# Attention scores as two 64-row products per head, and the mask inside the maximum instruction

**Trace summary.** The page is one execution under the profiler, slowest core; times in us unless marked ns, Lnnn a source line. Parts: engine busy times, 40 slices in busy tenths (PEclk is TensorE's granted clock), DMA queues, the critical chain, the costliest instruction groups (busy, mean ns, idle before and its releaser), DMA issues.

```text
span 613.3 us, 10902 instructions
## 1 busy us (share of the span) xinstructions
PE 546.7 (89%) x3566; PEld 411.2 (67%) x3566; DVE 447.9 (73%) x1061; ACT 305.9 (50%) x907; POOL 265.8 (43%) x352
## 2 busy tenths in 40 slices
PE   1899889777999999577998899999999998899996
PEld 1677767456888875355666687877787877685554
DVE  4799994596584446979868985899668787456764
ACT  2711223401343434356877677776786656425552
POOL 3778872134555514377437733585323432000000
PEclk9999999885999999789999999999999999999999
DMA  7991101905677663011001100014000000000111
GB/s 234 338 310 56 35 27 54 247 0 145 184 209 210 185 119 112 18 34 31 6 2 36 35 1 1 19 35 137 20 1 2 1 1 2 1 1 9 35 35 60
DMA packets 40205, 45.84 MB, mean 75 GB/s; under 512 B 11470, under 2 KB 33304, under 8 KB 40152
## 3 DMA queue, kind: packets, MB, share of 16 engines
q1 hardware_dynamic: 29176, 28.11, 15.7%
q0 software_dynamic: 3792, 10.36, 7.0%
q10 hardware_dynamic: 7184, 6.69, 3.2%
HBM read 32.67 MB, written 12.48 MB: 74 GB/s over the span
## 4 chain that ended last, share of the span: by engine, by line
PE 56%; DVE 25%; ACT 8%; issue 7%; POOL 2%; DMA 2%; DVEq 0%; SPq 0%; ACTq 0%; POOLq 0%
PE PS L765 7%; PE PS L868 5%; PE PS L944 5%; PE PS L637 5%; ACT WE L566 4%; PE PS L839 4%; DVE WE L1413 3%; PE PS L783 3%; PE PS L958 3%; DVE R L1519 2%; DVE X L1398 2%; PE PS L848 2%; PE PS L859 2%; PE PS L656 2%; PE PS L752 2%
## 5 line engine op out<-in xcount | busy, mean ns | idle before, releaser
L566 ACT ACTIVATE WE<-PS,R 128x128 f32<-128x128 f32 x256 | 89.9, 381 | 12.3 <-DVE R L1519 12.2
L1151 POOL TENSOR_TENSOR WE<-WE 64x512 f32<-64x512 f32 x32 | 43.3, 1352 | 118.5 <-issue 93.6
L839 PEld LDWEIGHTS PS<-AR,WE 128*128 128x128 f32 x512 | 68.4, 194 | 3.5 <-issue 1.3
L839 PE MATMUL PS<-AR,WE 128*128 128x128 f32 x512 | 68.4, 277 | 0.0
L637 PE MATMUL PS<-AR 128*128 128x336 f32 (+1 forms) x192 | 51.6, 420 | 17.8 <-DMA AR<-Z 13.3
L558 ACT ACTIVATE WE<-PS 128x1024 f32<-128x1024 f32 x32 | 32.8, 1024 | 61.0 <-PE PS L848 58.2
L1115 POOL DMA_INDIRECT XN<-Xn,tok x47 | 44.7, 951 | 39.8 <-PE PS L752 32.1
L566 ACT ACTIVATION_READ_ACCUMULATOR WE<-PS,R 128x1 f32 x256 | 56.5, 221 | 0.0
L637 PEld LDWEIGHTS PS<-AR 128*128 128x128 f32 x192 | 36.3, 196 | 29.5 <-issue 20.2
L765 PE MATMUL PS<-WE,XN 128*128 x188 | 51.9, 400 | 1.2 <-issue 0.5
L1081 POOL TENSOR_TENSOR AR<-CT 128x224 f32<-128x224 f32 (+6 forms) x105 | 47.3, 487 | 11.6 <-PE PS L637 11.6
(11 more groups left out here) (206 smaller groups left out, 1231.0 us busy)
## 6 DMA issues: line engine op xcount, KB each, us to landing
YG<-XN ACTq DMA_DIRECT2D x47, 128.0 KB, 3.5
X<-in_x SPq DMA_DIRECT2D x4, 512.0 KB, 6.0
AR<-Z SPq DMA_DIRECT2D x4, 512.0 KB, 9.9
WE<-in_Wd SPq DMA_DIRECT2D x1, 2048.0 KB, 13.3
Xn<-XN SPq DMA_DIRECT2D x16, 128.0 KB, 1.7
AR<-in_Wo SPq DMA_DIRECT2D x1, 2048.0 KB, 11.3
Xm<-X SPq DMA_DIRECT2D x32, 64.0 KB
X<-Xm SPq DMA_DIRECT2D x8, 256.0 KB, 3.7
```

Source lines behind the costliest of these rows:

```text
L566: ins = nc.scalar.activation(P[:, u % 2, i, :], bank(a)[:, b * 128:(b + 1) * 128], ACT.Exp, bias=nm[:, u % 2, i:i + 1], accum_out=rs[:, u ...
L839: ins = mm(bank(a)[:, b * 128:(b + 1) * 128], Q[:, u % 2, a, b * 128:(b + 1) * 128], keys[:, 4 * g + b, :], start=False, stop=(b == 3))
L1151: tt(Q[64:128, u % 2, 0, :], ra[64:128, u % 2, :], rbm[64:128, u % 2, :], ALU.add).then_inc(s.q_r, 1)
```

**Starting point.**

- median of 3 runs: 617.39 us (616.78 to 620.57)
- the profiled execution's own time: 615.21 us
- its span in the profile: 613.3 us
- TensorE busy: 546.7 us (89% of the span)
- VectorE busy: 447.9 us (73%)
- ScalarE busy: 305.9 us (50%)
- GpSimd busy: 265.8 us (43%)
- score products (L839), 512 records: 68.4 us busy
- row maxima (L1519), 64: 40.9 us busy, 679 ns each
- exponentials (L566), 256: 89.9 us busy, and 56.5 us to read their sums
- adds of the rotation (L1151, L1153), 32 each: 43.3 and 42.9 us busy

**Reference program.**

```python
q_rope = _rope(q_rope, lq)
k_rope = _rope(k_rope, lk)
scale = 1.0 / np.sqrt(HD + R).astype(np.float32)
scores = (jnp.einsum('bhqd,bkhd->bhqk', q_nope, k_nope) + jnp.einsum('bhqr,bkr->bhqk', q_rope, k_rope)) * scale
k_ids = jnp.arange(lk)[None, None, :]
qs = seg_id[:, :, None]
good = (k_ids <= qs) & (k_ids >= qs - LOOKBACK)
scores = jnp.where(good[:, None, :, :], scores, NEG)
attn = jax.nn.softmax(scores, axis=-1)
out = jnp.einsum('bhqk,bkhd->bqhd', attn, v).reshape(b, lq, H * HD)
return out @ W_o
```

**Modification.** Each score is made as two products over 64 rows that add up in PSUM: the plain part first, then the rotated part. The products of the two heads of a pair alternate between rows 0 to 63 and rows 64 to 127 of the array, one head's scores in bank 0 and the other's in bank 1. The projected queries are copied by one ScalarE instruction of 128 partitions instead of two of 64, and the rotation is summed by one GpSimd instruction of 128 partitions instead of two of 64; the weight of the rotated queries keeps its heads in order for that. The two mask products into the banks (a bf16 identity times the mask) are gone. VectorE's two row maxima of 128x512 become eight tensor_tensor_reduce instructions of 128x128: each adds the mask to a score, negates it, writes it to SBUF and takes the minimum. The exponential then reads that SBUF tile and overwrites it, with scale -1. The scores of the next step wait for the maxima instead of the exponentials.

```diff
--- before.py
+++ after.py
@@ -141,7 +141,8 @@
         blkf = small2[:, 32:64].rearrange("p (v t) -> p v t", v=2)
         SP4 = R2[:, 1024:1536].rearrange("p (v n) -> p v n", v=4)
 
-        Q = WE[:, 0:2048].rearrange("p (u h n) -> p u h n", u=2, h=2)
+        Qn = WE[:, 0:1024].rearrange("p (u n) -> p u n", u=2)
+        Qr = WE[:, 1024:2048].rearrange("p (u n) -> p u n", u=2)
         P = WE[:, 2048:4096].rearrange("p (u i k) -> p u i k", u=2, i=8)
         PT = WE[:, 4096:6144].rearrange("p (u i k) -> p u i k", u=2, i=8)
         ra = WE[:, 6144:7168].rearrange("p (u n) -> p u n", u=2)
@@ -515,8 +516,7 @@
                 act.wait_ge(s.proj_n, u + 1)
                 if u >= 2:
                     act.wait_ge(s.s_ready, 2 * u - 2)
-                nc.scalar.activation(Q[0:64, u % 2, 0, :], bank(2)[0:64, :], ACT.Copy)
-                nc.scalar.activation(Q[64:128, u % 2, 1, :], bank(2)[64:128, :], ACT.Copy).then_inc(s.q_n, 1)
+                nc.scalar.activation(Qn[:, u % 2, :], bank(2), ACT.Copy).then_inc(s.q_n, 1)
 
 
             act.wait_ge(s.ab_w, 8 * 16)
@@ -557,13 +557,11 @@
                         act.wait_ge(s.pv_ready, u - 2)
                     nc.scalar.activation(PT[:, (u - 1) % 2], bank(5, 2).rearrange("p a (i q) -> p (a i) q", i=4), ACT.Copy).then_inc(s.pt_sb, 1)
                 if u < 32:
-                    if u >= 2:
-                        act.wait_ge(s.p_xp, u - 1)
                     for a in range(2):
                         act.wait_ge(s.max_ready, 2 * u + a + 1)
                         for b in range(4):
                             i = 4 * a + b
-                            ins = nc.scalar.activation(P[:, u % 2, i, :], bank(a)[:, b * 128:(b + 1) * 128], ACT.Exp,
+                            ins = nc.scalar.activation(P[:, u % 2, i, :], P[:, u % 2, i, :], ACT.Exp, scale=-1.0,
                                                        bias=nm[:, u % 2, i:i + 1], accum_out=rs[:, u % 2, i:i + 1])
                         ins.then_inc(s.exp_done, 1)
                 if u + 2 < 32:
@@ -830,15 +828,18 @@
             def scores(u):
                 g = u // 8
                 pe.wait_ge(s.q_n, u + 1)
-                for a, keys in enumerate((K01, K10)):
-                    pe.wait_ge(s.q_r, 2 * u + a + 1)
-                    if u >= 1:
-                        pe.wait_ge(s.exp_done, 2 * u - 1 + a)
-                    mm(bank(a), identb, maskb[:, 4 * g:4 * g + 4, :].rearrange("p b k -> p (b k)"), start=True, stop=False)
+                for part, q in enumerate((Qn, Qr)):
+                    if part == 0 and u >= 1:
+                        pe.wait_ge(s.max_ready, 2 * u)
+                    if part == 1:
+                        pe.wait_ge(s.q_r, u + 1)
                     for b in range(4):
-                        ins = mm(bank(a)[:, b * 128:(b + 1) * 128], Q[:, u % 2, a, b * 128:(b + 1) * 128], keys[:, 4 * g + b, :],
-                                 start=False, stop=(b == 3))
-                    ins.then_inc(s.s_ready, 1)
+                        for lo in (0, 64):
+                            a = lo // 64
+                            ins = mm(bank(a)[:, b * 128:(b + 1) * 128], q[lo:lo + 64, u % 2, b * 128:(b + 1) * 128],
+                                     (K01, K10)[a ^ part][lo:lo + 64, 4 * g + b, :], start=(part == 0 and b == 0), stop=(part == 1 and b == 3))
+                            if part == 1 and b == 3:
+                                ins.then_inc(s.s_ready, 1)
 
             def transpose_probs(u):
                 pe.wait_ge(s.p_norm, u + 1)
@@ -966,7 +967,6 @@
             pe.wait_ge(s.qr_w, 16)
             project(0)
             project(1)
-            pe.wait_ge(s.mask, 4)
             pe.wait_ge(s.kr_sb, 1)
             pe.wait_ge(s.kr_mul, 2)
             for u in range(33):
@@ -1148,10 +1148,8 @@
                     pool.wait_ge(gat[b % 4], 32 * (b // 4 + 1))
                 if u >= 2:
                     pool.wait_ge(s.s_ready, 2 * u - 2)
-                tt(Q[64:128, u % 2, 0, :], ra[64:128, u % 2, :], rbm[64:128, u % 2, :], ALU.add).then_inc(s.q_r, 1)
-                pool.wait_ge(s.q_r, 2 * u + 1)
-                tt(Q[0:64, u % 2, 1, :], ra[0:64, u % 2, :], rbm[0:64, u % 2, :], ALU.add).then_inc(s.q_r, 1)
-                pool.wait_ge(s.q_r, 2 * u + 2)
+                tt(Qr[:, u % 2, :], ra[:, u % 2, :], rbm[:, u % 2, :], ALU.add).then_inc(s.q_r, 1)
+                pool.wait_ge(s.q_r, u + 1)
                 if 0 <= v + 2 < 24 and (v + 2) % 8 < 4:
                     gather(4 * ((v + 2) // 8 + 1) + (v + 2) % 8)
             rsqrt(8, 4, s.d_stats, 3, s.rstd4)
@@ -1408,7 +1406,7 @@
             def rope(u):
                 dve.wait_ge(s.proj, u + 1)
                 if u >= 2:
-                    dve.wait_ge(s.q_r, 2 * u - 2)
+                    dve.wait_ge(s.q_r, u - 1)
                 for dst, w in ((rbm, sinT), (ra, cosT)):
                     ins = tt(dst[:, u % 2, :].rearrange("p (b s) -> p b s", b=4), bank(3).rearrange("p (b s) -> p b s", b=4),
                              w.unsqueeze(1).to_broadcast([128, 4, 128]), ALU.mult)
@@ -1513,10 +1511,16 @@
             rope(1)
             for u in range(33):
                 if u < 32:
+                    if u >= 2:
+                        dve.wait_ge(s.p_xp, u - 1)
                     for a in range(2):
-                        h = slice(4 * a, 4 * a + 4)
-                        dve.wait_ge(s.s_ready, 2 * u + a + 1)
-                        red(nm[:, u % 2, h], bank(a).rearrange("p (i k) -> p i k", i=4), AX, ALU.max, negate=True).then_inc(s.max_ready, 1)
+                        dve.wait_ge(s.s_ready, 2 * u + 2)
+                        for b in range(4):
+                            i = 4 * a + b
+                            ins = nc.vector.tensor_tensor_reduce(P[:, u % 2, i, :], bank(a)[:, b * 128:(b + 1) * 128],
+                                                                 maskb[:, 4 * (u // 8) + b, :], scale=-1.0, scalar=-NEG,
+                                                                 op0=ALU.add, op1=ALU.min, accum_out=nm[:, u % 2, i:i + 1])
+                        ins.then_inc(s.max_ready, 1)
                 if u < 24 and u % 8 < 4:
                     combine(4 * (u // 8 + 1) + u % 8)
                 if u == FFN_SCALE + 1:
@@ -1629,7 +1633,7 @@
         "x": tiles(x), "ctxd": np.ascontiguousarray(back(tiles(ctx_2048), 2).reshape(128, NT, DK, 128).transpose(3, 2, 1, 0)), "segT": t(itok_BxS_0_1023), "gates": np.concatenate([np.asarray(g_xattn), np.asarray(g_ffn)]),
         "ssm": L0_xattn_ssm_kernel, "ssmD": L0_xattn_D, "WrT": t(L0_ffn_Wr), "rbias": L0_ffn_bias,
         "Wg": L0_ffn_Wg, "Wu": L0_ffn_Wu, "Wd": L0_ffn_Wd, "sWg": L0_ffn_sWg, "sWu": L0_ffn_sWu, "sWd": L0_ffn_sWd,
-        "Wkvc": back(L1_xattn_W_kvc, 0), "Wdq": L1_xattn_W_dq, "WuqT": t(L1_xattn_W_uq), "Wqr": np.asarray(L1_xattn_W_qr).reshape(QC, H // 2, 2, R)[:, :, ::-1, :][..., _rotation_order()],
+        "Wkvc": back(L1_xattn_W_kvc, 0), "Wdq": L1_xattn_W_dq, "WuqT": t(L1_xattn_W_uq), "Wqr": np.asarray(L1_xattn_W_qr).reshape(QC, H // 2, 2, R)[..., _rotation_order()],
         "WukT": t(L1_xattn_W_uk), "Wkr": np.asarray(L1_xattn_W_kr)[:, _rotation_order()], "WuvT": t(L1_xattn_W_uv), "Wo": L1_xattn_W_o,
         "w1T": t(L1_ffn_w1), "w3T": t(L1_ffn_w3), "w2T": t(L1_ffn_w2), "constf": cf,
     }
```

**Effect.** About level: a run takes 0.47% less time than it did.

The kernel after takes 616.44 us (median of 20 runs, 610.78 to 618.09), the kernel before 618.94 us (20 runs beside them, 614.5 to 622.38). The ratio is 0.9953, with a 95% interval of 0.993 to 0.9975: 0.5% faster, by some 3 us, where 624 us, 1.1% slower, had been forecast. The two profiled executions happen to have almost the same span (613.3 and 613.5 us); after, the first reciprocal starts 2.4 us later, and the 31 step times behind it make up 1.75 us. So the traces are read step by step.

A forecast was written before the change was run, and what follows sets the result against it. TensorE was taken to set the pace between about 310 and 510 us, with VectorE's order mattering too. From 617.4 us, -7 (mask products), +12 (combining steps) and +2 (first maximum) gave about 624 us, range 611 to 642.

The forecast's parts named there:

- ScalarE's and GpSimd's savings: Both engines' shorter work in the attention steps was claimed to lie off the path; no gain was counted.
- the new minimum instructions: Eight on VectorE were put at perhaps 2.2 us overlapped against 1.27 us for two maxima: about 1 us more a step.
- no idle time: VectorE in the 12 combining steps was said to have none to take the longer minima: +12 us.
- the strongest way to end not slower: Eight short VectorE instructions overlap to cost only 0.4 us more a step: +5 us against -10 on TensorE, about 612 us.
- the longer first maximum: In the first steps without output products exponentials wait for it, about +0.4 us in each of 5: +2 us.
- TensorE's gain: Without two mask products, some 0.25 us each where overlapped, 0.5 us less in about 15 steps without combining: -7 us.
- half height: On TensorE, sixteen half-height score products were claimed to cost what eight full ones did.
- row halves run side by side: On TensorE, row halves were taken to overlap as column halves seem to; otherwise the kernel passes 645 us.
- Banks that come free earlier: The freed banks were counted within the -10 us on TensorE in the case that reaches about 612 us.

**Why the prediction was wrong.**

**The main cause.** The attention runs in 32 steps, timed here from reciprocal to reciprocal; in twelve of them, the combining steps, VectorE also adds rows of the experts. The change makes the kernel 0.5% faster (616.44 us against 618.94) because GpSimd's sum of the rotation is one instruction of 128 partitions and 1.27 us instead of two of 64 partitions, one behind the other, 2.6 us together. In a combining step they ran beside VectorE's two combining instructions, whose tensors lie in SBUF, and stretched them from 0.48 us each to 0.87 and 1.37 us on average. With an add on GpSimd that nothing needs put behind the merged one, the kernel went to 626.93 us (ratio 1.0108 to before); with the second add of the kernel before cut from 512 to 16 columns and all else as it was, it fell to 612.29 us (0.9855). The merged add is thus worth 9 to 10 us by the medians, and 6 to 7 us by the step times outside steps in which TensorE's clock fell to its lower level; the rest of the change costs some 5 to 7 us.

**The step that failed.** The prediction held that ScalarE's and GpSimd's savings lie off the path, and that the 12 combining steps, without idle time on VectorE, would take the whole cost of the new minimum instructions, 12 us. It read "no idle time" as "only work of its own". In fact some 1.27 us of such a step (the mean of the eight steps between 310 and 430 us) was time in which VectorE's instructions were held by GpSimd; the eleven combining steps that can be measured fell from 90.2 to 84.9 us instead of rising by 11. They could not fall by the whole held time: the minima took 0.47 us of it, and in the step at 390 us TensorE, which never idles from 376 to 408 us, then sets 7.54 us. The sign was visible in the trace before: the same two instructions take 0.45 to 0.49 us each between 242 and 252 us, where no rotation sum runs, and the second takes 1.37 us in every combining step of the attention. Its durations in the kernel before (ns, shortest, median and longest):

```profile
L1398 DVE SCALAR_TENSOR_TENSOR X<-AR,wcB,X x16: 485/1373/1375, 243.3 to 419.9; 128x256 f32<-128x256 f32 x16
```

The Trainium skill has this contention on its page "SBUF — State Buffer", in "Who interferes with whom": a VectorE instruction with two SBUF inputs contends with a GpSimd instruction that reads SBUF, and one with at most one SBUF input, outside its two-port modes, does not. The traces agree with both: the combining instruction went from 0.48 to 1.37 us beside the add, the minimum instructions, with one input in PSUM, took 0.28 us on average beside it and 0.29 us elsewhere.

**The new instructions were mis-sized.** They were forecast to add 1 us a step. Eight of them take 1.74 us, since they start 0.21 us apart, against 1.27 us for two maxima: 0.47 us more. That is near the 0.4 us under which the prediction had named 612 us as the strongest way to end not slower; but it had put the gain, 10 us, on TensorE, and there it did not come.

**The steps in which VectorE waits for ScalarE were right in size by luck, and too few were counted.** Plus 0.4 us in each of 5 was forecast, for the longer first maximum alone; steps 4 to 7 went from 7.07 to 7.49 us on average. The first maximum gave 0.18 us of it (from its start to the first exponential 0.76 us before, 0.94 after). The rest, 0.28 us from the first exponential to the reciprocal, came from the exponentials, for which the forecast had nothing: they start 0.387 us apart instead of 0.345, and writing them to a tile of their own changed nothing. TensorE had been taken to set the pace from 310 to 510 us; but steps 24 to 31, from about 455 us on, lie in the same loop of maximum, exponentials, division and rotation and lost as well, 2.9 us together, where the forecast gave 15 steps without combining a gain.

**TensorE's gain was mis-sized.** Half a us in 15 steps was forecast, 7 us, at some 0.25 us for each mask product (a figure that the rows it names do not show; a mask product starts 0.23 us ahead of the first score behind it, 390.56 and 390.79 us). The scores' stretch fell from 2.23 to 1.99 us, 0.24 us a step, and outside the combining steps only steps 12 to 15 and 20 to 23 gained from it, 1.06 us in all. With full-height products and no mask products the stretch was 1.89 us, and the same eight steps gained 3.8 us (2.8 us with the second add cut short as well). So half height, which the forecast had as free, takes back most of the gain, as far as kernels that differ in ScalarE's copies too can tell. That row halves run side by side was right. On the Trainium skill's page "TensorEngine Tiling (Array Packing)", "Key Properties" says that different tiles can load weights and multiply in parallel; the trace agrees, with 16 half-height products in 1.99 us against 8 of full height in 1.89.

**Banks that come free earlier** were named as part of the way to a faster kernel. With the scores held back until the exponentials had ended, the kernel took 616.06 us (0.9927), no more than with the change, and behind step 3 only its last step was longer, by 1.4 us, at a lower granted clock. They matter more once mask products stand ahead of half-height scores: with the mask back in TensorE the steps 4 to 7 took at least 7.60 us each, 0.5 us more than before.

**The sum.** Forecast: 12 + 2 - 7 = +7 us. Measured in the step times of the two traces: -5.3 (combining, 2.1 of it in the first three steps, of which the first ran at a mean clock of 0.88 before and 1.00 after) + 1.7 (steps 4 to 7) + 2.9 (steps 24 to 31) - 1.1 (the others) = -1.8 us, where the medians give -2.5.

**What to carry to other kernels.**

Before calling an engine's savings off the path, look whether its instructions stretch those of another engine: compare the same instruction's duration beside the neighbour's work and away from it (here 1.37 and 0.48 us). "No idle time" on the engine that sets the pace does not mean that the time is its own. And move work into the wait that a loop over two engines leaves: with the ternary weights, and five of the rotations, ahead of the wait for the exponentials, the kernel with the change took 611.24 us, 0.9851 of before, where the change alone gave 0.9953. Nearly all of it came from the ternary weights; the rotations, moved in the same way, brought GpSimd's add beside the division and gained little, and in the kernel before, with its two adds, those steps grew by 1.95 us.

**What the runs showed of the hardware.**

- Held, not slowed: a 128x256 instruction of VectorE with its tensors in SBUF took 1.37 us beside a 1.3 us GpSimd add and ended 0.28 us after it, and 0.48 us alone. It goes by who starts first: where VectorE's instruction had started 0.12 us ahead of the add (268.47 us, before), it took its 0.48 us and the add 1.49 us instead of 1.26.
- Row halves of the array run side by side best when neighbours in the queue lie on different halves: 1.99 us for 16 products in turn, 2.75 us when four on one half are followed by four on the other.
- Eight VectorE instructions of 128x128 with an accumulated minimum start 0.21 us apart though each shows 0.285 us; the reads of their accumulators (83 ns) hide behind the next one.
- Exponentials of 128x128 with a sum start every 0.345 us when read from PSUM and every 0.387 us when read from SBUF and scaled by -1.
- Whether TensorE's granted clock falls does not go by the length of the wait alone: having idled 3.4 us in step 3, it kept full clock in the kernel before (8.1 us for the step) and fell to 0.50 in four other kernels that had idled 3.4 to 3.5 us there (10.4 to 10.6 us).
